# Another order of ScalarE and TensorE around the fourth group of tokens, one block's rows on two queues, and another order with idle transposes at the program's end

## The chip, the cores and the metric

The kernel runs on the eight cores of one Trainium2 chip, the same program on every core with other data. No core waits for another. The time of an execution is that of the slowest core, in microseconds (us); lower is better. Cores 0 to 3 are one die, 4 to 7 the other.

## The reference

One layer of a model on x (2 x 2048 x 256, float32), four steps, each with a layer norm in front and a residual sum behind:

```python
x = x + attn_a(layernorm(x))     # linear attention, 16 heads of 64, no softmax
x = x + ffn(layernorm(x))        # x @ weight.T + pooled(x) @ disha: one 256 x 256 matrix
x = x + attn_b(layernorm(x))     # causal softmax attention, 16 heads of 16, rotary embedding
x = x + ffn(layernorm(x))

# attn_b
q, k, v = rope(x @ wq + bq), rope(x @ wk + bk), x @ wv + bv
scores = where(causal, q @ k.T / sqrt(16), -inf)
out = softmax(scores) @ v @ wo + bo
```

## The kernel before, in words

Four cores share one of the two sequences. Each computes the first three norms and the keys and values for all 2048 tokens of its sequence, and softmax attention, W_o and the last ffn for its own 512 tokens. The tokens run in four groups of 512 (`g` = 0 to 3), each of four tiles of 128 tokens.

Every engine has a program written out by hand, with semaphores between them. On each engine instructions run in the order in which they stand, so an instruction that waits holds back all that stand behind it. TensorE is PE, VectorE DVE, ScalarE ACT, GpSimd POOL; SP only issues transfers, and ScalarE issues a few.

For each group, from the third norm on: VectorE takes the statistics (`after_ffn`), ScalarE makes the deviation with a square root (`deviation`), VectorE makes the scale and the shift from it (`scale_and_shift`), ScalarE normalizes four tiles (`third_norm`, the tile `xn3`), TensorE turns them (`turn_third`), ScalarE copies the turned tiles (`turned_third`), and TensorE makes five products, the items 0 to 4 of `keys_queries_values`: two of keys, one of queries, two of values, in two banks of PSUM in turn. ScalarE copies them out (`keys`, `queries`, `values`), and each product waits until the one two before it is copied. Then the rotary embedding follows: `swapped` on VectorE, `cosines`, `sines`, `rotated`, `rest` and `low` mostly on GpSimd, and `high` and `middle` on ScalarE, which split keys and queries into three bfloat16 parts. SP moves each part, as it is ready, into the stacked operands `kst` and `qst` by transfers of 256 KB and 64 KB.

The softmax needs a bound of each query's scores. TensorE makes bfloat16 scores for that (`bank_of_maxima`, line 1020) into two or three banks, and VectorE reduces each (line 774). The lists `EARLY`, `FIRST` and `SECOND` hold those that run while the last groups are made, `BESIDE` those beside the attention. `("rows", 0)` turns the maxima of block 0 into two rows for each head, which go by a transfer of 1 KB per head into the last two partitions of `qst`; the first scores wait for four of them (`m_first`).

The attention has 64 steps: `scores` on TensorE (line 1076), the exponential on ScalarE (line 643), a mask on GpSimd, `weigh` on TensorE (line 1092).

The end: after the last `weigh` (a bank named OV) VectorE copies the weighted values, TensorE turns them (`back`, line 1034), VectorE divides, TensorE turns the second half of the context (line 922), ScalarE copies it with a bias (line 650). Then TensorE multiplies with W_o twice, once with tokens along the columns for `x3T`, the operand of the last ffn (line 1230), and once with tokens along the partitions for the residual `xo` (line 940). VectorE adds the first to `x3T` (line 908), the second to `xo` (line 911), takes statistics, and scales the last ffn's product (line 899). SP writes the result.

Of the kernel before, what the change touches and what calls it, by code (L numbers as in the profile page):

```python
# [81 lines left out]
ROOM = 0  # L82
CLOSING = {("ctx", 0): -7, ("wo", 0): -4, ("turn", 0): -3, ("ffn", 0): 1, ("ctx", 1): 4, ("wo", 1): 6, ("turn", 1): 8}
# [76 lines left out]
def core_program(nc, ctx, io, out):  # L160
# [137 lines left out]
    def _(sp):  # L298
# [35 lines left out]
        for g in range(GROUPS):  # L334
            for p, ready in enumerate((hi_ok, mid_ok, low_ok)):
# [3 lines left out]
                for blk in range(NPROD):  # L339
                    rows = slice(blk, KROWS, NPROD)  # L340
# [125 lines left out]
    def _(act):  # L466
# [21 lines left out]
        def third_norm(g):  # L488
            e = LN[3, g]
            deviation(e)  # L490
# [92 lines left out]
        deviation(LN[2, 2])  # L583
        third_norm(0)
# [3 lines left out]
        deviation(LN[2, 3])  # L588
        third_norm(1)
# [8 lines left out]
        queries(1)  # L598
        third_norm(2)
# [3 lines left out]
        keys(2)  # L603
        middle(1)
        queries(2)
        third_norm(3)
        act.activation(sd[:, CLOSE, 1:2], eps[:, :], ACT.Exp).then_inc(table_ok, 1)
        turned_third(3)
        values(2)
        keys(3)  # L610
# [3 lines left out]
        for h in range(HG):  # L614
            act.dma_start(qst[KROWS:SROWS, h, 0:QB], m_row[:, 0, h * OT:(h + 1) * OT]).then_inc(m_first, 16)
# [39 lines left out]
    def _(dve):  # L655
# [213 lines left out]
        for item in EARLY[:2]:  # L869
            bank_of_maxima(item)  # L870
        swapped(2)
        for item in EARLY[2:]:
            bank_of_maxima(item)
# [3 lines left out]
        bank_of_maxima(("rows", 0))  # L877
        swapped(3)
        for item in SECOND:
            bank_of_maxima(item)  # L880
# [24 lines left out]
        dve.wait_ge(wo_ok, 1)  # L905
        for t in range(2):
            to = x3T[:, :, QB + t * P:QB + (t + 1) * P]
            dve.tensor_tensor(to, ps[:, TB, :].rearrange("p (c t) -> p c t", c=KC)[:, :, t * P:(t + 1) * P], to,
                              ALU.add).then_inc(x3_ok, 1)
        dve.wait_ge(wo_ok, 2)  # L910
        dve.tensor_tensor(xo[:, 2:4, :], ps[:, TB + 1, :].rearrange("p (t d) -> p t d", t=2), xo[:, 2:4, :], ALU.add).then_inc(x3_ok, 1)
        dve.wait_ge(x3_ok, 3)
        statistics(CLOSE, lambda j: xo[:, j, :], range(2, 4), CLOSE * GT + 2)
# [4 lines left out]
    def _(pe):  # L918
# [261 lines left out]
        for n in range(3, KQ_ITEMS):  # L1180
            for item in EARLY[2 * n - 6:2 * n - 4]:
                bank_of_maxima(item)
            keys_queries_values(2, (n,))
        turn_third(3)
        for n in range(3):
# [3 lines left out]
        keys_queries_values(3, (3,), [("rows", 0)])  # L1189
        for item in SECOND[:3]:  # L1190
            bank_of_maxima(item)
        keys_queries_values(3, (4,), SECOND[3:5])
        for item in SECOND[5:]:
# [111 lines left out]
```

## Time and profile before

| | us |
|---|---|
| median of 3 runs (lowest, highest) | 261.36 (260.7, 263.65) |
| the profiled execution | 260.9 |
| its span, slowest core (core 3) | 259.0 |
| spans of the eight cores | 255.4 to 259.0 |
| TensorE busy on core 3 | 233.6 (90%) |
| VectorE busy on core 3 | 168.2 (65%) |
| ScalarE busy on core 3 | 133.1 (51%) |

The profile is of one execution, and its busy times and rows are those of its slowest core where no other is named. The span goes from the first to the last instruction; the execution's own time is 1.9 us above it.

### The profile page before, as it was taken

The page shows a single profiled execution, that of the slowest core. Times are in us where ns is not written, and L with a number is a line of the kernel's source. Part 1 is how long each engine was busy: PE and PEld are TensorE (multiplying, and loading weights), DVE is VectorE, ACT ScalarE, POOL GpSimd, SP SyncE. Part 2 cuts the span into 40 slices and gives each one's busy share as a digit, 9 for nine tenths or more (in the row PEclk, how much of TensorE's full clock was granted, in tenths as well). Part 3 has the DMA queues.
Part 4 walks back from the last instruction along what each step waited for, and adds up shares of the span by engine and source line. Part 5 has one row for each costly group of instructions (what it writes and reads, how often), then busy time and mean ns, then how long its engine had stood idle before and what let it go on. Part 6 is the DMA issues. An engine that isn't in the chain of part 4 may idle for free.

```text
span 259.0 us, 6616 instructions; the slowest of 8 cores (255.4 to 259.0 us)
## 1 busy us (share of the span) xinstructions
PE 233.6 (90%) x2561; PEld 155.9 (60%) x2561; DVE 168.2 (65%) x433; ACT 133.1 (51%) x219; POOL 79.2 (31%) x104
## 2 busy tenths in 40 slices
PE   0899999999899997787899888999999999899865
PEld 0787588888577774444445455665555554676543
DVE  3631331879547996367789999979889887322134
ACT  4485230123663746743427444585676666467820
POOL 4001000000041457948968623362221221112200
PEclk9999999999999999999979999999999999999967
DMA  6999970000000826505504424000000000000011
GB/s 175 275 325 225 288 277 32 12 0 0 4 0 21 232 53 178 127 3 152 155 4 106 128 79 104 5 3 3 1 3 3 3 3 3 1 3 4 1 43 41
DMA packets 21121, 19.89 MB, mean 77 GB/s; under 512 B 8034, under 2 KB 20066, under 8 KB 20962
## 3 DMA queue, kind: packets, MB, share of 16 engines
q1 hardware_dynamic: 21018, 19.45, 27.0%
q8 instruction: 22, 0.36, 0.6%
q14 instruction: 9, 0.07, 0.1%
q10 hardware_dynamic: 72, 0.00, 0.0%
HBM read 10.37 MB, written 0.52 MB: 42 GB/s over the span
## 4 chain that ended last, share of the span: by engine, by line
PE 61%; DVE 22%; ACT 7%; issue 4%; DMA 3%; POOL 1%; SPq 0%; POOLq 0%; DVEq 0%; ACTq 0%
PE ps L940 11%; PE ps L1076 11%; PE ps L1092 10%; DVE pm L774 10%; PE ps L1020 10%; PE ps L1102 3%; PE ps L922 3%; PE ps L1155 3%; DMA x<-in_x 3%; PE ps L1116 3%; DVE region_p L739 2%; PE ps L993 1%; DVE ps L771 1%; ACT xn L495 1%; DVE region_p L751 1%
## 5 line engine op out<-in xcount | busy, mean ns | idle before, releaser
L643 ACT ACTIVATE region_p<-ps 128x1024 f32<-128x1024 f32 (+3 forms) x96 | 69.1, 772 | 46.7 <-PE ps L1076 46.6
L774 DVE TENSOR_REDUCE pm<-ps 128x1 f32<-128x512 f32 (+2 forms) x128 | 76.2, 633 | 14.3 <-PE ps L1020 11.5
L1020 PE MATMUL ps<-region_k,qst 96*32 96x512 bf16 (+3 forms) x640 | 49.7, 357 | 8.0 <-DVE pm L774 5.8
L446 POOL TENSOR_TENSOR region_p<-region_p,seen 128x128 int32<-128x128 int32 x64 | 28.6, 456 | 77.5 <-ACT region_p L643 77.2
L1092 PE MATMUL ps<-region_p,vu 128*17 128x256 f32 (+7 forms) x768 | 39.0, 322 | 0.5 <-ACT region_p L643 0.4
L1076 PE MATMUL ps<-qst,region_k 98*128 98x256 bf16 (+7 forms) x384 | 38.4, 242 | 0.5 <-ACT region_p L643 0.4
L1076 PEld LDWEIGHTS ps<-qst,region_k 98*128 98x128 bf16 x384 | 29.6, 97 | 12.4 <-issue 4.9
L1020 PEld LDWEIGHTS ps<-region_k,qst 96*32 96x32 bf16 x640 | 14.4, 95 | 26.5 <-DVE pm L774 15.6
L1092 PEld LDWEIGHTS ps<-region_p,vu 128*17 128x17 f32 x768 | 20.1, 98 | 16.3 <-issue 1.9
L399 POOL TENSOR_TENSOR region_p<-region_p,region_r 128x1024 f32<-128x1024 f32 x4 | 9.4, 2361 | 40.2 <-ACT region_p L512 40.2
L940 PE MATMUL ps<-wqkvo,region_t 128*128 128x256 f32 x80 | 20.9, 401 | 0.4 <-DVE region_t L799 0.4
L1102 PE MATMUL ps<-region_k 128*128 128x256 f32 (+1 forms) x64 | 13.2, 365 | 6.7 <-ACT region_k L554 6.0
L477 ACT ACTIVATE region_p<-ps 128x512 f32<-128x512 f32 x16 | 8.6, 586 | 16.8 <-PE ps L922 16.8
L940 PEld LDWEIGHTS ps<-wqkvo,region_t 128*128 128x128 f32 x80 | 14.9, 197 | 3.4 <-issue 1.2
L771 DVE CUSTOM_DVE_ANT_0 ps<-ps,masks 128x128 f32<-128x128 f32 (+3 forms) x32 | 15.7, 491 | 1.5 <-PE ps L1020 1.2
L1102 PEld LDWEIGHTS ps<-region_k 128*128 128x128 f32 x64 | 11.3, 214 | 8.3 <-issue 6.0
L993 PE MATMUL ps<-region_t,wqkvo 128*128 128x512 f32 x32 | 14.7, 598 | 1.4 <-ACT vu L520 1.4
L940 PE MATMUL ps<-weff,region_p 128*128 128x256 f32 x64 | 14.5, 380 | 0.0
L940 PE MATMUL ps<-m_sb,region_p 128*128 128x256 f32 x60 | 13.4, 379 | 0.0
L940 PEld LDWEIGHTS ps<-weff,region_p 128*128 128x128 f32 x64 | 11.9, 190 | 1.9 <-issue 0.4
L940 PEld LDWEIGHTS ps<-m_sb,region_p 128*128 128x128 f32 x60 | 11.3, 190 | 1.5
L428 POOL TENSOR_TENSOR hml<-region_p,hml 128x1280 bf16<-128x1280 f32 x4 | 11.4, 2858 | 2.5 <-ACT hml L535 2.5
(125 smaller groups left out, 286.5 us busy)
## 6 DMA issues: line engine op xcount, KB each, us to landing
region_k<-hml SPq DMA_DIRECT2D x24, 256.0 KB, 3.2
region_r<-in_rope SPq DMA_DIRECT2D x1, 2048.0 KB, 17.8
x<-in_x SPq DMA_DIRECT2D x3, 512.0 KB, 8.5
qst<-hml SPq DMA_DIRECT2D x24, 64.0 KB, 2.8
region_k<-in_wvT_a SPq DMA_DIRECT2D x1, 1024.0 KB, 13.7
region_k<-in_wkT_a SPq DMA_DIRECT2D x1, 1024.0 KB, 15.7
region_k<-in_woT_a SPq DMA_DIRECT2D x1, 1024.0 KB, 19.1
region_k<-in_wq_a SPq DMA_DIRECT2D x4, 256.0 KB, 11.0
```

The lines of the kernel that those rows point to most:

```text
L399: pool.tensor_tensor(kc[g % 2][:, :, 0:GTOK], kf[:, :, 0:GTOK], rope[:, 0:1, cols].to_broadcast([P, KC, GTOK]), ALU.mult).then_inc(cos_ok, 1)
L428: pool.tensor_tensor(hml[:, 2, :, :], kc[g % 2], hml[:, 1, :, :], ALU.subtract).then_inc(low_ok, 1)
L446: pool.tensor_tensor(tile, tile, seen[:, :].unsqueeze(1).to_broadcast([P, HG, OT]), ALU.mult).then_inc(hid_ok, 1)
L643: act.activation(prob[:, s % SLOTS_P, :, off:], ps[:, bank:bank + 2, :].rearrange("p b (h t) -> p (b h) t", t=QB)[:, :, off:], ACT.Exp, sc ...
L771: dve.tensor_tensor_reduce(bank[:, 0:keys], bank[:, 0:keys], mask_q[:, GTOK - keys:], 1.0, 3 * NEG, ALU.add, ALU.max, to).then_inc(mx_done, 1)
L774: dve.tensor_reduce(to, bank[:, 0:keys], AX.X, ALU.max).then_inc(mx_done, 1)
L940: last = pe.matmul(ps[:, bank, (j % 2) * D:(j % 2 + 1) * D], lhsT[:, c, j * P:(j + 1) * P], w[:, c, :], start=(c == chunks[0]), stop=(c == ...
L993: last = pe.matmul(ps[:, bank, :], wk[:, c, n * P:(n + 1) * P], xt[:, c, :], start=(c == 0), stop=(c == KC - 1))
L1020: last = pe.matmul(ps[h * COLS:(h + 1) * COLS, bank, 0:keys], qst[0:KROWS, u * HG + h, (j * GT + a) * OT:(j * GT + a + 1) * OT], kst[0:KRO ...
L1076: last = pe.matmul(to[:, off:], kst[:, u * HG + h, kb * P:(kb + 1) * P], qst[:, u * HG + h, half * QB + off:(half + 1) * QB], start=True, ...
L1092: last = pe.matmul(ps[h * COLS:h * COLS + VW, OV, off:QB], vu[:, kb, u * HG + h, :], prob[:, s % SLOTS_P, h, off:], start=(kb == 0), stop= ...
L1102: last = pe.matmul(ps[:, KB + c, c * P:D], tile[:, c * P:(c + 1) * P], tile[:, c * P:D], start=(g == 0 and j == 0), stop=(g == GROUPS - 1 ...
```

## The change

On ScalarE the deviation is taken out of `third_norm` and called ahead of it; for the fourth group it stands ahead of `middle(1)`, the norm ahead of `queries(2)`, and the load of the table for the exponential, which one small activation causes, goes behind `values(2)`. On VectorE all four early maxima stand ahead of `swapped(2)`, and two of `SECOND` ahead of `swapped(3)`. TensorE follows in the same order, with the fourth group's turn ahead of the last values product of the third. Of block 0's four row transfers two are issued by SP, in the middle of the third group's. At the end TensorE turns the identity four times at each of three places, into bank 1 that nothing reads any more, and the product by tokens stands ahead of the transposed one, which goes to bank OV.

```diff
+IDLE_TURNS = 4
 # SP, in the loop over the parts of a group
+                    if (g, p, blk) == (2, 0, 3):
+                        sp.wait_ge(mx_done, MAX_INDEX["rows", 0] + 1)
+                        for h in range(2, HG):
+                            sp.dma_start(qst[KROWS:SROWS, h, 0:QB], m_row[:, 0, h * OT:(h + 1) * OT]).then_inc(m_first, 16)
 # ScalarE
         def third_norm(g):
             e = LN[3, g]
-            deviation(e)
             act.wait_ge(nb_ok, GROUPS + g + 1)
...
+        deviation(LN[3, 2])
         third_norm(2)
         values(1)
         turned_third(2)
         high(1)
         keys(2)
+        deviation(LN[3, 3])
         middle(1)
+        third_norm(3)
         queries(2)
-        third_norm(3)
-        act.activation(sd[:, CLOSE, 1:2], eps[:, :], ACT.Exp).then_inc(table_ok, 1)
         turned_third(3)
         values(2)
+        act.activation(sd[:, CLOSE, 1:2], eps[:, :], ACT.Exp).then_inc(table_ok, 1)
         keys(3)
         queries(3)
         high(2)
         act.wait_ge(mx_done, MAX_INDEX["rows", 0] + 1)
-        for h in range(HG):
+        for h in range(2):
             act.dma_start(qst[KROWS:SROWS, h, 0:QB], m_row[:, 0, h * OT:(h + 1) * OT]).then_inc(m_first, 16)
 # VectorE
-        for item in EARLY[:2]:
+        for item in EARLY:
             bank_of_maxima(item)
         swapped(2)
-        for item in EARLY[2:]:
-            bank_of_maxima(item)
...
         bank_of_maxima(("rows", 0))
+        for item in SECOND[:2]:
+            bank_of_maxima(item)
         swapped(3)
-        for item in SECOND:
+        for item in SECOND[2:]:
             bank_of_maxima(item)
...
-        dve.wait_ge(wo_ok, 1)
+        for t in range(2):
+            dve.wait_ge(wo_ok, t + 1)
+            dve.tensor_tensor(xo[:, 2 + t, :], ps[:, TB + t, t * D:(t + 1) * D], xo[:, 2 + t, :], ALU.add).then_inc(x3_ok, 1)
+        dve.wait_ge(x3_ok, 2)
+        for j in range(2, 4):
+            dve.bn_stats(st[:, CLOSE, j, :], xo[:, j, :]).then_inc(stats, 1)
+        dve.wait_ge(wo_ok, 3)
         for t in range(2):
             to = x3T[:, :, QB + t * P:QB + (t + 1) * P]
-            dve.tensor_tensor(to, ps[:, TB, :]...
+            dve.tensor_tensor(to, ps[:, OV, :]...
-        dve.wait_ge(wo_ok, 2)
-        dve.tensor_tensor(xo[:, 2:4, :], ps[:, TB + 1, :].rearrange("p (t d) -> p t d", t=2), xo[:, 2:4, :], ALU.add).then_inc(x3_ok, 1)
-        dve.wait_ge(x3_ok, 3)
-        statistics(CLOSE, lambda j: xo[:, j, :], range(2, 4), CLOSE * GT + 2)
+        aggregate(CLOSE, range(2, 4), CLOSE * GT + 2)
 # TensorE
-        for n in range(3, KQ_ITEMS):
-            for item in EARLY[2 * n - 6:2 * n - 4]:
-                bank_of_maxima(item)
-            keys_queries_values(2, (n,))
+        for item in EARLY[:2]:
+            bank_of_maxima(item)
+        keys_queries_values(2, (3,))
+        for item in EARLY[2:]:
+            bank_of_maxima(item)
         turn_third(3)
+        keys_queries_values(2, (4,))
...
-        keys_queries_values(3, (3,), [("rows", 0)])
-        for item in SECOND[:3]:
+        keys_queries_values(3, (3,), [("rows", 0)] + SECOND[:2])
+        for item in SECOND[2:4]:
             bank_of_maxima(item)
-        keys_queries_values(3, (4,), SECOND[3:5])
-        for item in SECOND[5:]:
+        keys_queries_values(3, (4,))
+        for item in SECOND[4:]:
             bank_of_maxima(item)
...
+        def idle_turns():
+            for _ in range(IDLE_TURNS):
+                pe.transpose(ps[:, 1, 0:P], ident[:, :], ident[:, :])
+
         for s in range(len(STEPS) - PV_LAG, len(STEPS)):
             weigh(s)
+        idle_turns()
         bank_of_maxima(("back", len(BLOCKS) - 1))
+        idle_turns()
...
         transposes(0, 1, lambda j: vals[:, j, :], range(KC - 1, KC)).then_inc(c_tr, 1)
+        idle_turns()
         pe.wait_ge(c_sb, 1)
+        for t in range(2):
+            token_major(2 + t, TB + t, ctxT, wo, range(KC - 1, KC)).then_inc(wo_ok, 1)
         for c in range(KC):
-            last = pe.matmul(ps[:, TB, c * QB:(c + 1) * QB], ...
+            last = pe.matmul(ps[:, OV, c * QB:(c + 1) * QB], ...
         last.then_inc(wo_ok, 1)
-        for j in range(2, 4):
-            last = token_major(j, TB + 1, ctxT, wo, range(KC - 1, KC))
-        last.then_inc(wo_ok, 1)
-        for j in range(2, 4):
-            pe.wait_ge(x3_ok, j - 1)
-            token_major(j, MB + j % 2, x3T, weff).then_inc(ff_ok, 1)
+        for t in range(2):
+            pe.wait_ge(x3_ok, 3 + t)
+            token_major(2 + t, MB + t, x3T, weff).then_inc(ff_ok, 1)
```

ScalarE between the third group's keys and the fourth's stood as follows before (505 keys, 535 `middle`, 512 queries, 470 the deviation, 495 the norm, 607 the table load and its activation, 477 the copy of turned tiles, 520 values):

```order
L505 ACTIVATE region_p<-ps,biases 128x512 x2
L535 ACTIVATE hml<-region_p 128x1280
L512 ACTIVATE region_p<-ps,biases 128x128 x2
L470 ACTIVATE sd<-mv,eps 128x4
L495 ACTIVATE xn<-x,nb,rs 128x256 x4
L607 ACT_TABLE_LOAD
L607 ACTIVATE sd<-eps 128x1
L477 ACTIVATE region_t<-ps 128x2x256 x2
L520 ACTIVATE vu<-ps 128x32x16 x2
```

and stands so now, with other line numbers for the same operations:

```order
L510 ACTIVATE region_p<-ps,biases 128x512 x2
L476 ACTIVATE sd<-mv,eps 128x4
L540 ACTIVATE hml<-region_p 128x1280
L500 ACTIVATE xn<-x,nb,rs 128x256 x4
L517 ACTIVATE region_p<-ps,biases 128x128 x2
L483 ACTIVATE region_t<-ps 128x2x256 x2
L525 ACTIVATE vu<-ps 128x32x16 x2
L618 ACT_TABLE_LOAD
L618 ACTIVATE sd<-eps 128x1
```

The deviation moved up past `middle`, the norm past the queries, and the table load down past the turned tiles and the values.

TensorE at the same place before (1020 and 1025 the early maxima, 940 the values products, 922 the fourth group's turn, 993 its first keys):

```order
L940 MATMUL ps<-wqkvo,region_t 128x256 x4
L1020 MATMUL ps<-region_k,qst 32x384 x4
L1025 MATMUL ps<-hide_q,ident_b 32x128 x4
L1020 MATMUL ps<-region_k,qst 32x512 x4
L1025 MATMUL ps<-hide_q,ident_b 32x128 x4
L940 MATMUL ps<-wqkvo,region_t 128x256 x4
L922 MATMUL ps<-ident,xn 128x128 x8
L993 MATMUL ps<-region_t,wqkvo 128x512 x2
```

and now:

```order
L952 MATMUL ps<-wqkvo,region_t 128x256 x4
L1032 MATMUL ps<-region_k,qst 32x384 x4
L1037 MATMUL ps<-hide_q,ident_b 32x128 x4
L1032 MATMUL ps<-region_k,qst 32x512 x4
L1037 MATMUL ps<-hide_q,ident_b 32x128 x4
L934 MATMUL ps<-ident,xn 128x128 x8
L952 MATMUL ps<-wqkvo,region_t 128x256 x4
L1005 MATMUL ps<-region_t,wqkvo 128x512 x2
```

The turn and the second values product changed places.

TensorE's last instructions from the last `weigh` on, before:

```order
L1092 MATMUL ps<-region_p,vu 17x32 x4
L1034 MATMUL ps<-ident,region_r 128x128 x2
L922 MATMUL ps<-ident,region_r 128x128 x2
L1230 MATMUL ps<-region_t,wqkvo 128x256 x2
L940 MATMUL ps<-wqkvo,region_t 128x256 x2
L940 MATMUL ps<-weff,region_t 128x256 x4
```

and now:

```order
L1104 MATMUL ps<-region_p,vu 17x32 x4
L1237 MATMUL ps<-ident 128x128 x4
L1046 MATMUL ps<-ident,region_r 128x128 x2
L1237 MATMUL ps<-ident 128x128 x4
L934 MATMUL ps<-ident,region_r 128x128 x2
L1237 MATMUL ps<-ident 128x128 x4
L952 MATMUL ps<-wqkvo,region_t 128x256 x2
L1253 MATMUL ps<-region_t,wqkvo 128x256 x2
L952 MATMUL ps<-weff,region_t 128x256 x4
```

Three times four turns of the identity (line 1237) were added, and the two products with W_o changed places.

## Rows read from the trace of the kernel before

**Rows 1.** Spans and mean granted TensorE clock, three of the eight cores.

```profile
core 3: 259.0 us, clock 0.979
...
core 5: 258.2 us, clock 0.986
...
core 7: 255.4 us, clock 1.000
```

**Rows 2.** The page's chain that ended last, shares of the span.

```profile
PE 61%; DVE 22%; ACT 7%; issue 4%; DMA 3%; POOL 1%; SPq 0%; POOLq 0%; DVEq 0%; ACTq 0%
```

**Rows 3.** Timeline of TensorE, core 3: start, us, operation, [idle before, releaser].

```profile
99.47 1.99 PE L940 MATMUL ps<-wqkvo,region_t 128*128 128x256 f32 x8
103.08 0.35 PE L1020 MATMUL ps<-region_k,qst 96*32 96x384 bf16 x4 [1.62 <-DVE pm L774]
...
108.07 1.96 PE L993 MATMUL ps<-region_t,wqkvo 128*128 128x512 f32 x4 [1.40 <-ACT vu L520]
...
124.13 0.83 PE L1076 MATMUL ps<-qst,region_k 98*128 98x256 bf16 x8
```

**Rows 4.** Timeline of ScalarE, core 3; ACTq is its transfers.

```profile
100.04 1.27 ACT L535 ACTIVATE hml<-region_p 128x1280 bf16<-128x1280 f32 x1 [1.06 <-POOL region_p L422]
...
101.72 0.29 ACT L470 ACTIVATE sd<-mv,eps 128x4 f32<-128x4 f32 x1
102.87 2.08 ACT L495 ACTIVATE xn<-x,nb,rs 128x256 f32<-128x256 f32 x4 [0.86 <-DVE nb L701]
104.96 1.28 ACT L607 ACT_TABLE_LOAD   x1
...
118.33 3.15 ACTq L615 DMA_DIRECT2D qst<-m_row  x4
```

**Rows 5.** Timeline of VectorE, core 3.

```profile
99.27 0.38 DVE L665 BATCH_NORM_AGGREGATE mv<-st 128x2 f32<-128x6 f32 x4
...
102.26 0.58 DVE L701 TENSOR_SCALAR nb<-mv,rs 128x1 f32<-128x1 f32 x4
102.75 0.61 DVE L774 TENSOR_REDUCE pm<-ps 128x1 f32<-128x128 f32 x2
```

**Rows 6.** Timelines of GpSimd (`low(1)`) and of SP's queue, core 3.

```profile
101.39 2.61 POOL L428 TENSOR_TENSOR hml<-region_p,hml 128x1280 bf16<-128x1280 f32 x1 [1.38 <-ACT hml L535]
...
119.03 0.60 SPq L342 DMA_DIRECT2D region_k<-hml  x1
```

**Rows 7.** Timeline of TensorE at the end, core 3.

```profile
246.57 0.25 PE L1092 MATMUL ps<-region_p,vu 128*17 128x32 f32 x8 [0.17 <-POOL region_p L446]
...
248.48 0.69 PE L922 MATMUL ps<-ident,region_r 128*128 128x128 f32 x2 [0.62 <-DVE region_r L790]
```

**Rows 8.** Windows of core 3: busy us PE, PEld, DVE, ACT, POOL; clock; DMA share; GB/s.

```profile
65.00:69.00 4.00, 3.10 (x25) 2.49 (x24) 2.78 (x12) 2.54 (x6) 0.00 (x0) 1.00 0.02 6
130.00:132.00 2.00, 1.85 (x24) 0.74 (x20) 1.60 (x4) 0.00 (x0) 2.00 (x3) 0.50 0.00 0
250.00:252.00 2.00, 2.00 (x5) 1.59 (x6) 0.15 (x1) 0.00 (x0) 0.00 (x0) 0.50 0.38 131
```

**Rows 9.** Timeline of TensorE at the end, core 7.

```profile
244.97 0.25 PE L1092 MATMUL ps<-region_p,vu 128*17 128x32 f32 x8 [0.17 <-POOL region_p L446]
...
246.89 0.44 PE L922 MATMUL ps<-ident,region_r 128*128 128x128 f32 x2 [0.63 <-DVE region_r L790]
247.89 1.13 PE L1230 MATMUL ps<-region_t,wqkvo 128*128 128x256 f32 x4 [0.56 <-ACT region_t L650]
248.86 1.03 PE L940 MATMUL ps<-wqkvo,region_t 128*128 128x256 f32 x4
249.72 1.89 PE L940 MATMUL ps<-weff,region_t 128*128 128x256 f32 x8
```

**Rows 10.** Timeline of VectorE at the end, core 7.

```profile
249.06 0.75 DVE L908 TENSOR_TENSOR region_t<-ps,region_t 128x256 f32<-128x256 f32 x2 [1.24 <-PE ps L1230]
...
252.25 0.88 DVE L899 SCALAR_TENSOR_TENSOR region_r<-ps,rs,region_r 128x256 f32<-128x256 f32 x2
```

More of the change, by code:

```diff
@@ L583, in _ @@
         deviation(LN[2, 2])
+        deviation(LN[3, 0])
         third_norm(0)
@@ L588, in _ @@
         deviation(LN[2, 3])
+        deviation(LN[3, 1])
         third_norm(1)
@@ L903, in _ @@
         finish(0, lambda t: ff_first[:, t, :])
-        dve.wait_ge(wo_ok, 1)
+        for t in range(2):
[5 more added lines that the diff above has]
+        dve.wait_ge(wo_ok, 3)
         for t in range(2):
             to = x3T[:, :, QB + t * P:QB + (t + 1) * P]
-            dve.tensor_tensor(to, ps[:, TB, :].rearrange("p (c t) -> p c t", c=KC)[:, :, t * P:(t + 1) * P], to,
+            dve.tensor_tensor(to, ps[:, OV, :].rearrange("p (c t) -> p c t", c=KC)[:, :, t * P:(t + 1) * P], to,
                               ALU.add).then_inc(x3_ok, 1)
-        dve.wait_ge(wo_ok, 2)
-        dve.tensor_tensor(xo[:, 2:4, :], ps[:, TB + 1, :].rearrange("p (t d) -> p t d", t=2), xo[:, 2:4, :], ALU.add).then_inc(x3_ok, 1)
-        dve.wait_ge(x3_ok, 3)
-        statistics(CLOSE, lambda j: xo[:, j, :], range(2, 4), CLOSE * GT + 2)
+        aggregate(CLOSE, range(2, 4), CLOSE * GT + 2)
         finish(1, lambda t: ps[:, MB + t, t * D:(t + 1) * D])
@@ L1220, in _ @@
                 first_tile(FIRST_TILE[s + 1])
+        def idle_turns():
+            for _ in range(IDLE_TURNS):
+                pe.transpose(ps[:, 1, 0:P], ident[:, :], ident[:, :])
         for s in range(len(STEPS) - PV_LAG, len(STEPS)):
             weigh(s)
+        idle_turns()
         bank_of_maxima(("back", len(BLOCKS) - 1))
+        idle_turns()
         pe.wait_ge(mx_done, len(MAX_ORDER))
         transposes(0, 1, lambda j: vals[:, j, :], range(KC - 1, KC)).then_inc(c_tr, 1)
+        idle_turns()
         pe.wait_ge(c_sb, 1)
+        for t in range(2):
+            token_major(2 + t, TB + t, ctxT, wo, range(KC - 1, KC)).then_inc(wo_ok, 1)
         for c in range(KC):
-            last = pe.matmul(ps[:, TB, c * QB:(c + 1) * QB], wo[:, KC - 1, c * P:(c + 1) * P], ctxT[:, KC - 1, QB:],
+            last = pe.matmul(ps[:, OV, c * QB:(c + 1) * QB], wo[:, KC - 1, c * P:(c + 1) * P], ctxT[:, KC - 1, QB:],
                              start=True, stop=True)
         last.then_inc(wo_ok, 1)
-        for j in range(2, 4):
-            last = token_major(j, TB + 1, ctxT, wo, range(KC - 1, KC))
-        last.then_inc(wo_ok, 1)
-        for j in range(2, 4):
-            pe.wait_ge(x3_ok, j - 1)
-            token_major(j, MB + j % 2, x3T, weff).then_inc(ff_ok, 1)
+        for t in range(2):
+            pe.wait_ge(x3_ok, 3 + t)
+            token_major(2 + t, MB + t, x3T, weff).then_inc(ff_ok, 1)
 def tokens_of(c):
```

## The prediction

> **What bounds the kernel now.** I looked first at the cores' spans [rows 1], since the time is that of the slowest core, then at the chain of waits for the engine that carries the end, then at the stretch of the program that each edit touches, engine by engine. The clock column is the first thing to see: core 7 ran all its matmuls at 2.4 GHz (clock 1.000) and took 255.4 us; core 3 had 0.979 and took 259.0; core 5 lies between. So some 3.6 us separate equal programs. The chain belongs mostly to TensorE, with VectorE second [rows 2].
>
> Two stretches matter. The first is 99 to 108 us, where the third group of tokens gives place to the fourth. TensorE stands idle twice there: 1.62 us, put down to VectorE's maxima, and 1.40 us, put down to ScalarE's copy of the values [rows 3]. Behind both stands ScalarE's order [rows 4]: it idles 1.06 us for GpSimd, does `middle(1)` and `queries(2)`, only then the deviation of the fourth group's norm (101.72), waits 0.86 us until VectorE has made the shift from it, normalizes (2.08 us), loads a table (1.28 us) and only then copies turned tiles and values. VectorE had the statistics ready at 99.65 (99.27 + 0.38) but the shift at 102.84, and its maxima stand behind the shift in its queue [rows 5].
>
> The second is the end. After its last `weigh` core 3 needs 259.0 - (246.57 + 0.25) = 12.2 us, core 7 only 255.4 - (244.97 + 0.25) = 10.2 us [rows 1, 7, 9]. Two transposes that take 0.44 us on core 7 take 0.69 us on core 3, and its granted clock at 250 to 252 us is 0.50, 1.2 GHz [rows 7, 8, 9]. Ahead of the fall TensorE did short pieces of work between waits of 0.17 to 0.62 us [rows 7]. So 2.0 us of core 3's lateness is the clock at the end. The other 1.6 us (246.8 against 245.2) was lost earlier; a spell at 0.50 around 130 us [rows 8] is part of it.
>
> **The change part by part.** *The fourth group.* I walk it through on core 3's times. The deviation now stands ahead of `middle(1)`: the statistics end at 99.65, so it runs about 99.7 to 100.0, inside the 1.06 us of idle time that ends at 100.04; it costs nothing there. If another core's statistics came later, each tenth would delay `middle(1)` by a tenth. From ScalarE's deviation to the end of the shift it took 102.84 - 101.72 = 1.12 us before, so the shift is there at about 100.8 instead of 102.84, and the first two maxima follow at once, 0.6 us, to 101.4 [rows 5]. TensorE's values product ends at 99.47 + 1.99 = 101.46 [rows 3]: the 1.62 us wait goes.
>
> Next late: `third_norm(3)` runs behind `middle(1)`, 101.25 to 103.3, and `queries(2)` behind it (some 0.5 us, the time between `middle(1)`'s end and the deviation before [rows 4]), to 103.8, which is 2.0 us later than before. Who waits for `queries(2)`? GpSimd's cosines of that group, but GpSimd is in `low(1)` until 101.39 + 2.61 = 104.00 anyway [rows 6]; VectorE's `swapped(2)`, which is moved behind all four early maxima; and the second values product on TensorE, whose bank it frees. TensorE is at the turn of the fourth group at about 102.0 (two maxima, some 0.55 us, behind 101.46). The turn needs two normalized tiles at a time, there at 102.3 and 103.3: waits of about 0.3 and 0.5 us. It ends at 103.8, as the bank comes free; the values product takes 1.99 us, to 105.8. ScalarE meanwhile copies the turned tiles and the first values by 105.3. So the keys of the fourth group start at about 105.8 instead of 108.07 [rows 3]: **2.2 us gained**. The table load is now behind the values, about 106.4 to 107.7, while TensorE runs the first keys product to 107.8; it is covered by some 0.1 us, and without that cover the keys' copy, and what waits for it, would be late by at most its 1.28 us [rows 4]. As bounds on the whole: 3.0 us (both waits gone) and 0 (all of it comes back as a wait for the norm).
>
> *The second unit's maxima and block 0's rows.* The two first maxima of `SECOND` go ahead of the second half of a values product, and VectorE reduces them before `swapped(3)`. TensorE then waits about 0.7 us for the rows where the half product stood, and no longer 1.2 us for the shuffle, but the last four maxima stand together and wait for VectorE. By the same walk TensorE reaches the first scores within 0.1 us of where it was. I count 0, with bounds of -0.5 and +0.5 us. The rows' four transfers took ScalarE 3.15 us to issue [rows 4], now 1.6 us; this frees `values(3)` and `middle(2)` by over a microsecond, and neither is late. The other two transfers sit on SP's queue behind four transfers of `high(2)`; the last of them is issued at 119.03 [rows 6], so the rows go out at about 119.7 to 120.9, ahead of 118.33 + 3.15 = 121.48 on ScalarE before. Two transfers of the group go out 1.2 us later; then SP waits for `middle(2)` anyway. Cost 0; if the rows landed late, each microsecond after 124.13, the first scores [rows 3], would be one lost.
>
> After that VectorE and TensorE release each other in turn, so the 2.2 us should hold to the end.
>
> *The turns of the identity.* Three times four transposes, into a bank whose scores are long read. Two transposes take 0.44 us from start to last end and 24 of them 3.10 us, 0.13 each [rows 8, 9]; four take the array some 0.5 us. The waits that they fill are 0.56 to 0.63 us [rows 9]. At 2.4 GHz they cost 0 to 0.1 us each; at 1.2 GHz (0.69 us for two) about 0.3 us each. What they may bring is the clock. Evidence: at 65 to 69 us TensorE did nothing but transposes with gaps between, 3.10 us busy of 4, and the clock stayed 1.00 [rows 8]. With the turns the end has the same look. I count **2.0 us**, the difference between the two cores' ends; bounds 0 - 0.9 (three times 0.3 lost) and 2.0.
>
> The Trainium skill speaks against this edit: "TensorE: Matmul & The Clock Gate", Part 4, says that a transpose in transpose mode does not count as activity of the array in the way a matmul does. By it the clock would fall as before, and the sum would lose the 2.0 us; the 65 to 69 us row does not look like it.
>
> *W_o by tokens first.* On core 7 the two token products (1.03 us) now run ahead of the transposed ones (1.13 us) [rows 9]; VectorE adds and takes statistics of its tokens while TensorE does the transposed ones, which then start `x3T`'s two adds (0.75 us) [rows 10] some 0.8 us later than before. The last product so starts at about 250.6 instead of 249.72, takes 1.89 us, to 252.5, and the two last scale operations, which began at 252.25 [rows 10], end 0.2 us earlier than before, the second one bound by the product. At 1.2 GHz, where the products are longer, it is about even. **0.2 us**, bounds -0.3 and +0.4.
>
> **The sum** on the profiled execution: span 259.0 - 2.2 - 2.0 - 0.2 = 254.6; the execution took 260.9, 1.9 above its span, so 256.5. The median of the runs, 261.36, is 0.46 above that execution, which would make 257.0; a slowest core without core 3's earlier loss would be up to 1.6 us better, 254.9. I take **256.4 us**.
>
> **The rivals.** (a) *The turns do not hold the clock*, on all cores or on one in a bad phase; the slowest core decides, so one suffices. Then core 3 ends at 246.8 - 2.2 + 12.2 + 0.3 = 257.1, the time is 259.0. For it: TensorE did transposes between the waits before, too, and the clock fell all the same. Against: the row at 65 to 69 us. The skill's rule gives this case. (b) *The middle's gain does not arrive*: the turn now stands ahead of the values product, and TensorE waits for the norm what it waited for the maxima; with the end's gains alone 256.5 + 2.2 = 258.7. For: the norm and `queries(2)` follow each other on one engine. Against: the walk leaves 0.8 us of waits out of 3.0. (c) *Slower, by the clock*: the spells at 1.2 GHz come more often, as in the spell at 130 us. Each costs up to 1.6 us ahead of the end and 2.0 at the end; with the end's spell back (259.0) and two more on the slowest core, 259.0 + 2 x 1.6 = 262.2, slower than 261.36 from the second one on. Against: the new order leaves TensorE fewer waits, not more.
>
> **How the numbers follow.** Forecast 0.60; (a) 0.23; (b) 0.12; (c) 0.05. The range goes from 255.0 (no earlier loss) to 259.2, which holds (a) and (b). One per cent, about what a measurement of this kernel can tell, is 2.6 us: below 258.75 is faster. That is the forecast, under half of (a), as its time lies at the bound, and half of (b): 0.60 + 0.10 + 0.06, with a little more for the forecast's better side: 0.77; the same 0.18; slower 0.05.
>
> **What would show it.** In the changed profile: no wait of over 0.6 us on TensorE between 99 and 106 us, and the fourth group's keys starting near 105.8; the deviation ahead of `middle(1)`; first scores near 121.9 instead of 124.13; all eight cores at clock 1.00 after the last `weigh`, 10.0 us from there to the end; spans within some 1.5 us of each other. It is wrong if a new wait stands before the turn or the first scores, if the clock falls at the end on any core, or if the turns end after the copy that they are to cover.

## The result and the profile after

| | before | changed |
|---|---|---|
| median of the runs, us | 261.36 | 261.7 |
| ratio of the undisturbed runs, without one of 261.7 us (95% interval) | 1 | 0.9937 (0.9913 to 0.9961) |
| undisturbed cores: mean span, us (before: on the three chips of the experiments) | 257.21 to 257.55 | 255.98 |
| of those, cores at 2.4 GHz throughout: mean span, us | 255.72 to 256.08 | 254.90 |

In 11 of the 23 runs of the changed kernel, and in nearly all runs of the experiments below that keep its new middle (in none of the 23 of before beside it, 2 of 14 of `end_only`, none of 12 of `fill_before`), some cores show a granted clock of 0.81 through more than half of the program and take 17 us or more longer; such runs and cores are left out of every comparison here, so that by the medians of all runs nothing is gained, and several experiments have no ratio, or (`fill`, `rows_act`, `spread`) only one of 1.05 to 1.06 from such runs, and are read by cores. The change makes the kernel faster by 0.63% (0.39 to 0.87), 259.7 us instead of 261.36. The forecast was 256.4 us, range 255.0 to 259.2, and faster by over 1%: both missed.

The profiled execution has six undisturbed cores. Two of them, with span and mean clock, against [rows 1]:

```profile
core 0: 256.4 us, clock 0.993
...
core 3: 254.3 us, clock 1.000
```

TensorE of core 3, around the fourth group and at the first scores, against [rows 3] (934 is the turn, 952 the values, 1005 the keys, 1032 the maxima, 1088 the scores):

```profile
99.55 1.99 PE L952 MATMUL ps<-wqkvo,region_t 128*128 128x256 f32 x8
101.48 0.35 PE L1032 MATMUL ps<-region_k,qst 96*32 96x384 bf16 x4
...
102.54 0.63 PE L934 MATMUL ps<-ident,xn 128*128 128x128 f32 x4 [0.38 <-ACT xn L500]
103.52 0.63 PE L934 MATMUL ps<-ident,xn 128*128 128x128 f32 x4 [0.35 <-ACT xn L500]
104.03 1.97 PE L952 MATMUL ps<-wqkvo,region_t 128*128 128x256 f32 x8
105.83 1.88 PE L1005 MATMUL ps<-region_t,wqkvo 128*128 128x512 f32 x4
108.61 0.50 PE L1032 MATMUL ps<-region_k,qst 96*32 96x512 bf16 x8 [0.90 <-DMA qst<-hml]
...
110.30 1.98 PE L1005 MATMUL ps<-region_t,wqkvo 128*128 128x512 f32 x4
112.22 0.56 PE L1032 MATMUL ps<-region_k,qst 96*32 96x512 bf16 x8
...
122.58 0.83 PE L1088 MATMUL ps<-qst,region_k 98*128 98x256 bf16 x8
```

The waits of 1.62 and 1.40 us are gone, two of 0.38 and 0.35 us for the norm have come, and the keys start at 105.83 instead of 108.07: the walk said 105.8. But a new wait of 0.90 us, for transfers into `qst`, stands ahead of the maxima that follow the first keys product. The first scores come at 122.58, 1.55 us earlier than before, not 2.2.

Core 0 at the same place:

```profile
108.98 0.47 PE L1032 MATMUL ps<-region_k,qst 96*32 96x512 bf16 x8 [1.19 <-DMA qst<-hml]
...
110.17 0.72 PE L1032 MATMUL ps<-region_k,qst 96*32 96x512 bf16 x8 [0.66 <-DVE pm L783]
...
110.93 3.37 PE L1005 MATMUL ps<-region_t,wqkvo 128*128 128x512 f32 x4
114.23 0.56 PE L1032 MATMUL ps<-region_k,qst 96*32 96x512 bf16 x8
```

The wait is 1.19 us here, a second one of 0.66 us for VectorE follows (the kernel before had that one too, 0.69 us), and the keys product behind both takes 3.37 us instead of core 3's 1.98. Core 0's windows show why (columns as in [rows 8]):

```profile
110.00:112.00 2.00, 1.82 (x14) 0.91 (x15) 1.34 (x4) 0.00 (x0) 1.86 (x2) 0.58 0.00 0
112.00:114.00 2.00, 2.00 (x4) 0.62 (x2) 0.00 (x0) 0.00 (x0) 1.20 (x1) 0.56 0.04 8
...
250.00:252.00 2.00, 1.24 (x6) 0.76 (x5) 1.96 (x7) 0.00 (x0) 0.00 (x0) 1.00 0.23 81
```

Right behind the two waits the granted clock falls to half. From the first row behind the transfers' wait to the maxima behind the keys product core 0 needs 114.23 - 108.98 = 5.25 us, core 3 112.22 - 108.61 = 3.61: the spell costs 1.64 us. At the end, where core 3 had 0.50 before, the clock is 1.00.

ScalarE of core 3, against [rows 4] (476 the deviation, 540 `middle`, 500 the norm, 624 the rows' transfers):

```profile
99.78 0.30 ACT L476 ACTIVATE sd<-mv,eps 128x4 f32<-128x4 f32 x1 [0.72 <-DVE mv L674]
100.14 1.27 ACT L540 ACTIVATE hml<-region_p 128x1280 bf16<-128x1280 f32 x1
101.32 2.06 ACT L500 ACTIVATE xn<-x,nb,rs 128x256 f32<-128x256 f32 x4
...
106.64 1.28 ACT L618 ACT_TABLE_LOAD   x1
...
116.98 1.85 ACTq L624 DMA_DIRECT2D qst<-m_row  x2
```

The deviation lies in idle time, `middle(1)` starts at 100.14 as it did at 100.04, and the norm follows with no wait. VectorE has the shift ready by 100.90, against [rows 5]:

```profile
99.37 0.38 DVE L674 BATCH_NORM_AGGREGATE mv<-st 128x2 f32<-128x6 f32 x4
...
100.32 0.58 DVE L710 TENSOR_SCALAR nb<-mv,rs 128x1 f32<-128x1 f32 x4
100.82 0.61 DVE L783 TENSOR_REDUCE pm<-ps 128x1 f32<-128x128 f32 x2
```

GpSimd's `low(1)` and SP's queue, against [rows 6]: the last of the second group's low parts is issued at 104.83, and the two rows that SP now issues go out at 118.34.

```profile
101.49 2.61 POOL L434 TENSOR_TENSOR hml<-region_p,hml 128x1280 bf16<-128x1280 f32 x1 [1.38 <-ACT hml L540]
...
104.83 0.61 SPq L350 DMA_DIRECT2D qst<-hml  x1
...
118.34 1.39 SPq L345 DMA_DIRECT2D qst<-m_row  x2
```

The view of the transfers between 99 and 110 us gives their size and the median time from issue to landing:

```profile
qst<-hml SPq DMA_DIRECT2D x5, 64.0 KB, 3.6
```

104.83 + 3.6 = 108.4: that is where the new wait ends (the last of the five takes 3.6 us by itself, too), and it starts from `low(1)`'s end at 104.10. The chain from there on (GpSimd's low part, SP's issue, landing) holds nothing that the change made earlier; the last issue was at 104.63 before, 0.2 us earlier than now. Before, the same maxima began at 108.07 + 1.9 = 110.0, behind everything, and so the transfers never showed.

The end on core 3, TensorE (1237 the turns, 1253 the transposed product) and VectorE, against [rows 9, 10] of core 7:

```profile
243.88 0.25 PE L1104 MATMUL ps<-region_p,vu 128*17 128x32 f32 x8 [0.17 <-POOL region_p L452]
244.07 0.66 PE L1237 MATMUL ps<-ident 128*128 128x128 f32 x4
...
245.80 0.44 PE L934 MATMUL ps<-ident,region_r 128*128 128x128 f32 x2 [0.19 <-DVE region_r L799]
...
246.80 1.13 PE L952 MATMUL ps<-wqkvo,region_t 128*128 128x256 f32 x4
247.77 1.03 PE L1253 MATMUL ps<-region_t,wqkvo 128*128 128x256 f32 x4
249.56 1.99 PE L952 MATMUL ps<-weff,region_t 128*128 128x256 f32 x8 [0.77 <-DVE region_t L923]
```

```profile
251.59 0.48 DVE L908 SCALAR_TENSOR_TENSOR region_r<-ps,rs,region_r 128x256 f32<-128x256 f32 x1 [0.31 <-PE ps L952]
```

From the end of the last `weigh` to the first product with W_o it takes 246.80 - 244.13 = 2.67 us, on core 7 before 247.89 - 245.22 = 2.67: the turns cost nothing. From there to the span's end it takes 7.5 us, as before: the order of the two products gives nothing. The end takes 10.0 to 10.3 us, now on every undisturbed core.

### The profile page after: what moved, and what is told of

Same layout as the page of the kernel before. It is cut to its first block, busy times and chain, and to the rows that moved or that the text cites. A ratio compares the mean times of both kernels' runs of the same rounds, so it can differ in the third digit from the quotient of the medians.

```text
span 273.9 us, 6641 instructions; the slowest of 8 cores (254.3 to 273.9 us)
## 1 busy us (share of the span) xinstructions
PE 253.6 (93%) x2573; PEld 163.7 (60%) x2573; DVE 170.8 (62%) x434; ACT 133.4 (49%) x219; POOL 79.2 (29%) x104
## 4 chain that ended last, share of the span: by engine, by line
PE 72%; DVE 15%; ACT 5%; issue 4%; DMA 3%; POOL 1%; SPq 0%; DVEq 0%; ACTq 0%; POOLq 0%
PE ps L1088 13%; PE ps L1104 13%; PE ps L1032 13%; PE ps L952 12%; DVE pm L783 6%; PE ps L1114 5%; PE ps L934 3%; PE ps L1167 3%; PE ps L1128 3%; DMA qst<-hml 2%; DVE region_p L760 1%; PE ps L1011 1%; PE ps L1005 1%; DVE region_p L756 1%; PE ps L1046 1%
## 5 line engine op out<-in xcount | busy, mean ns | idle before, releaser
L1032 PE MATMUL ps<-region_k,qst 96*32 96x512 bf16 (+3 forms) x640 | 54.8, 401 | 6.2 <-DVE pm L783 4.0
L1104 PE MATMUL ps<-region_p,vu 128*17 128x256 f32 (+7 forms) x768 | 45.4, 363 | 0.3 <-ACT region_p L652 0.2
L1088 PE MATMUL ps<-qst,region_k 98*128 98x256 bf16 (+7 forms) x384 | 44.3, 265 | 0.1
L1088 PEld LDWEIGHTS ps<-qst,region_k 98*128 98x128 bf16 x384 | 32.9, 106 | 15.7 <-issue 5.9
L1104 PEld LDWEIGHTS ps<-region_p,vu 128*17 128x17 f32 x768 | 21.8, 107 | 21.6 <-ACT region_p L652 2.3
L952 PE MATMUL ps<-wqkvo,region_t 128*128 128x256 f32 x80 | 21.5, 413 | 0.3 <-DVE region_t L808 0.2
L1114 PEld LDWEIGHTS ps<-region_k 128*128 128x128 f32 x64 | 11.9, 225 | 7.8 <-issue 6.4
L1005 PE MATMUL ps<-region_t,wqkvo 128*128 128x512 f32 x32 | 16.2, 646 | 0.0
```

The lines of the kernel that those rows point to most:

```text
L952: last = pe.matmul(ps[:, bank, (j % 2) * D:(j % 2 + 1) * D], lhsT[:, c, j * P:(j + 1) * P], w[:, c, :], start=(c == chunks[0]), stop=(c == ...
L1005: last = pe.matmul(ps[:, bank, :], wk[:, c, n * P:(n + 1) * P], xt[:, c, :], start=(c == 0), stop=(c == KC - 1))
L1032: last = pe.matmul(ps[h * COLS:(h + 1) * COLS, bank, 0:keys], qst[0:KROWS, u * HG + h, (j * GT + a) * OT:(j * GT + a + 1) * OT], kst[0:KRO ...
L1088: last = pe.matmul(to[:, off:], kst[:, u * HG + h, kb * P:(kb + 1) * P], qst[:, u * HG + h, half * QB + off:(half + 1) * QB], start=True, ...
L1104: last = pe.matmul(ps[h * COLS:h * COLS + VW, OV, off:QB], vu[:, kb, u * HG + h, :], prob[:, s % SLOTS_P, h, off:], start=(kb == 0), stop= ...
L1114: last = pe.matmul(ps[:, KB + c, c * P:D], tile[:, c * P:(c + 1) * P], tile[:, c * P:D], start=(g == 0 and j == 0), stop=(g == GROUPS - 1 ...
```

## The experiments

Each ran beside the kernel before on the same chip; `end_only`, `middle_only`, `no_turns` and `keys_first` shared one chip, `fill`, `old_wo`, `rows_act` and `spread` a second, `fill_before` and `again` a third. The table holds undisturbed cores over all runs of a kernel: their number, the share with no spell at 1.2 GHz (mean clock at least 0.998), with about one (0.99 to 0.998) and with more (below 0.99: several, or one that lasts longer, as on core 5 of the kernel before, whose only spell goes from about 247.5 to 254 us), and the mean spans, of all of them and of those without a spell. The chip of the changed kernel's own runs is not on record; the others are best compared with before on their own chip; its row has the three chips in the order just given.

| kernel | cores | none / one / more | mean span | without a spell |
|---|---|---|---|---|
| before, three chips | 128; 86; 136 | .37/.34/.30; .30/.24/.45; .37/.35/.29 | 257.55; 257.42; 257.21 | 256.08; 255.72; 255.79 |
| changed; `again` | 146; 54 | .43/.42/.15; .39/.48/.13 | 255.98; 255.58 | 254.90; 254.32 |
| `end_only` | 104 | .62/.36/.02 | 256.75 | 255.98 |
| `middle_only` | 34 | .15/.53/.32 | 256.78 | 255.16 |
| `no_turns` | 42 | .26/.43/.31 | 256.70 | 254.94 |
| `keys_first` | 50 | .88/.12/0 | 254.16 | 253.86 |
| `fill` | 28 | .96/.04/0 | 254.54 | 254.50 |
| `old_wo` | 32 | .22/.69/.09 | 255.76 | 254.36 |
| `rows_act` | 24 | .33/.38/.29 | 256.00 | 254.16 |
| `spread` | 30 | .27/0/.73 | 256.60 | 253.35 |
| `fill_before` | 96 | .84/.11/.04 | 256.17 | 255.84 |

Where the spells lie, from windows of 2 us over the undisturbed cores of each profiled execution (cores with a window below 0.9 there, of how many; falls behind the last product are not counted):

| kernel | 104 to 107 | 110 to 115 | at the end, 246 to 254 | elsewhere |
|---|---|---|---|---|
| before | 0 of 8 | 0 | 5 | 1 (130) |
| `middle_only` | 0 of 8 | 5 | 5 | 1 (130) |
| changed; `again` | 0 of 6; 0 of 4 | 4; 2 | 0; 0 | 0; 0 |
| `no_turns` | 0 of 6 | 5 | 1 | 2 (157) |
| `old_wo`; `rows_act` | 0 of 6; 0 of 4 | 2; 1 | 0; 0 | 1 (156); 0 |
| `keys_first`; `fill` | 0 of 2; 0 of 4 | 0; 0 | 0; 0 | 0; 0 |
| `end_only` | 2 of 8 | 0 | 0 | 0 |
| `fill_before` | 0 of 8 | 0 | 0 | 2 (157) |
| `spread` | 0 of 6 | 0 | 0 | 5 (120 to 134) |

**The end alone, the middle alone.** `end_only` is the kernel before with the turns and the new order of W_o; `middle_only` is the changed kernel with the end of before.

```diff
 # end_only: the kernel before, and
+        idle_turns()
         bank_of_maxima(("back", len(BLOCKS) - 1))
+        idle_turns()
...
 # middle_only: the changed kernel, and
-        idle_turns()
         bank_of_maxima(("back", len(BLOCKS) - 1))
-        idle_turns()
...
```

> The kernel before with the new end alone (turns of the identity, W_o by tokens first). Theory 1 (the turns hold the clock at the end; the order of W_o is worth nothing): no core falls to 1.2 GHz after the last weigh, the end takes 10.2 us on every core instead of up to 12.2, and the slowest core gains 1.5 to 2 us: a ratio of 0.992 to 0.995. Theory 2 (turns in transpose mode do not hold it): the clock falls on some cores as before, ratio 0.999 to 1.003.

> The changed kernel with the end of before. Theory 1 (the fourth group's gain is eaten by a wait for the second group's part transfers at the first FIRST maximum, 0.9 to 1.4 us, and by a spell at 1.2 GHz right behind it that costs 1.6 us on most cores): first FIRST near 108.6, 1.3 us earlier than before, first scores at 122.6 on cores without the spell and after 124 on cores with it; ratio 0.998 to 1.004. Theory 2 (the middle brings its 2.2 us and the end nothing): ratio 0.990 to 0.993.

`end_only` has a ratio of 0.9964 (0.9936 to 0.9991), some 0.9 us, less than the 1.5 to 2 us expected. No core of it falls at the end, and the share without a spell rises from .37 to .62; without a spell its cores are as long as before's (255.98 against 256.08). So the end's whole gain is the clock. Two of its eight cores fall elsewhere, behind the wait of 1.6 us that the fourth group had from the start; TensorE of core 6 (944 the values product, 1.99 us elsewhere):

```profile
103.88 0.35 PE L1024 MATMUL ps<-region_k,qst 96*32 96x384 bf16 x4 [1.64 <-DVE pm L775]
...
104.60 3.45 PE L944 MATMUL ps<-wqkvo,region_t 128*128 128x256 f32 x8
```

`middle_only` gives no ratio; its one undisturbed run took 261.21 us, where the median of before on that chip is 261.51. Its profiled execution has both kinds of spell, on core 0 one behind the new wait and one at the end, as these windows show; its cores without a spell, only five, have about the changed kernel's length (255.16 against 254.90).

```profile
112.00:114.00 2.00, 2.00 (x4) 0.67 (x2) 0.54 (x2) 0.00 (x0) 2.00 (x1) 0.50 0.03 8
...
250.00:252.00 2.00, 2.00 (x5) 1.64 (x6) 0.00 (x0) 0.00 (x0) 0.00 (x0) 0.50 0.38 130
```

**No turns.** The changed kernel, with W_o's new order but no turns.

```diff
-IDLE_TURNS = 4
+IDLE_TURNS = 0
```

> The changed kernel without the idle turns (IDLE_TURNS = 0), W_o by tokens first kept. Theory 1: cores fall to 1.2 GHz at the end again and need up to 12.2 us from the last weigh; 1.5 to 2 us slower than the changed kernel, a ratio of 0.999 to 1.003 to the kernel before. Theory 2: as the changed kernel, 0.992 to 0.996.

The share without a spell is .26 against .43 and .39, and one of six profiled cores falls at the end; without a spell the span is 254.94 against 254.90. The loss of 1.5 to 2 us that I expected does not show: the mean span is 0.7 us longer (256.70 against 255.98). By itself that is weak, since most of its spells lie at 110 to 115 us. All profiled executions together are clearer: without turns 11 of 22 undisturbed cores fall at the end (before, `middle_only`, `no_turns`), with turns none of 48. The new order of W_o is not what does it: `old_wo` below has the turns and the old order, and none of its six cores falls; and the ten falls of before and `middle_only` all begin before the first product with W_o has ended, so before the order can matter (on core 3 of before near 248.3 us, that product from 249.74). The turns are what holds the clock.

**The wait at the first maxima.** `keys_first` puts both keys products ahead of the maxima that need the second group's transfers. `fill` leaves the wait and turns the identity in it.

```diff
 # keys_first
-        for n in range(3):
-            keys_queries_values(3, (n,))
-            for item in FIRST[0:4] if n == 0 else FIRST[2 + 2 * n:4 + 2 * n]:
-                bank_of_maxima(item)
+        keys_queries_values(3, (0, 1))
+        for item in FIRST[0:4]:
+            bank_of_maxima(item)
+        keys_queries_values(3, (2,))
+        for item in FIRST[4:8]:
+            bank_of_maxima(item)
 # fill: ahead of FIRST's maxima, behind the first keys product
+            if n == 0:
+                for _ in range(6):
+                    pe.transpose(ps[:, 1, 0:P], ident[:, :], ident[:, :])
```

> The changed kernel with both keys products of the fourth group ahead of the first four FIRST maxima, so that TensorE has 1.9 us of work while the part transfers land. Theory 1: no wait for a transfer at FIRST, no spell at 1.2 GHz at 111 to 114 us on most cores, first scores 0.3 to 0.7 us earlier than in the changed kernel; ratio 0.985 to 0.990. If the spell has another cause than the waits there (theory 3), it stays, and the ratio is that of the changed kernel, 0.992 to 0.995.

> The changed kernel with six more turns of the identity between the fourth group's first keys product and the first FIRST maximum, in the wait for the part transfers. The wait stays (the transfers land when they land), so cores at full clock take what they take in the changed kernel, 254.9 us. Theory 1 (the spell at 1.2 GHz at 111 to 114 us comes from the waits there): with the turns it goes from most cores, and cores at full clock are 0.7 and more of the undisturbed ones instead of 0.43; their mean span falls by some 0.6 us, ratio 0.988 to 0.992. Theory 3 (it has another cause, such as the bfloat16 maxima themselves): as many spells as in the changed kernel, ratio 0.992 to 0.996.

TensorE of core 0 in `keys_first`:

```profile
105.98 3.60 PE L1005 MATMUL ps<-region_t,wqkvo 128*128 128x512 f32 x8
109.50 0.46 PE L1032 MATMUL ps<-region_k,qst 96*32 96x512 bf16 x8
...
122.21 0.83 PE L1088 MATMUL ps<-qst,region_k 98*128 98x256 bf16 x8
```

The maxima start at 109.50 without a wait. The share without a spell is .88 (`middle_only` and `no_turns` on the same chip: .15 and .26). Those cores take 253.86 us, 2.2 us less than before on that chip, where `again` below gains 1.5 on its own: the price of the wait is some 0.75 us by this, and without it the 2.2 us of the prediction arrive. The one undisturbed run took 258.05 us, against a median of 261.51 before. `fill`, core 0:

```profile
108.13 0.82 PE L1204 MATMUL ps<-ident 128*128 128x128 f32 x6
109.63 0.47 PE L1033 MATMUL ps<-region_k,qst 96*32 96x512 bf16 x8 [0.68 <-DMA qst<-hml]
...
111.32 1.98 PE L1006 MATMUL ps<-region_t,wqkvo 128*128 128x512 f32 x4
```

The wait ends for the same transfers, 0.68 us of it still idle, but the keys product takes 1.98 us, and .96 of the cores have no spell (`old_wo` and `rows_act` on the same chip, with the wait unfilled: .22 and .33). The second wait, for VectorE, stays in both kernels (0.69 and 0.66 us on core 0). The spell thus comes from TensorE's idleness in the transfers' wait; wait and spell are two separate losses. Both are read by cores, and the sample of `fill` is small.

**Parts that I had counted at little.** `old_wo` has the old order of W_o and keeps the turns, `rows_act` issues all four rows on ScalarE, `spread` puts both keys products first and distributes the maxima over the later products. `again` is the changed kernel once more.

```diff
 # old_wo: the transposed product first again
-        for t in range(2):
-            token_major(2 + t, TB + t, ctxT, wo, range(KC - 1, KC)).then_inc(wo_ok, 1)
         for c in range(KC):
-            last = pe.matmul(ps[:, OV, ...
+            last = pe.matmul(ps[:, TB, ...
         last.then_inc(wo_ok, 1)
+        for j in range(2, 4):
+            last = token_major(j, TB + 1, ctxT, wo, range(KC - 1, KC))
...
 # rows_act
-        for h in range(2):
+        for h in range(HG):
             act.dma_start(qst[KROWS:SROWS, h, 0:QB], m_row[:, 0, ...
 # spread
+        keys_queries_values(3, (0, 1))
+        for n in range(2):
+            for item in FIRST[2 * n:2 * n + 2]:
+                bank_of_maxima(item)
+            if n == 0:
+                keys_queries_values(3, (2,))
+        keys_queries_values(3, (3,), FIRST[4:6])
...
```

> The changed kernel with the order of W_o of before, the idle turns kept. Theory 1 (the order of W_o moves the wait from the statistics to the last product and is worth nothing): cores at full clock within 0.1 us of the changed kernel's 254.9, from the last weigh to the end 10.0 to 10.2 us. The prediction's step (0.2 us gained): 255.1.

> The changed kernel with all four row transfers of block 0 on ScalarE again. If the two queues are worth nothing (as the prediction has it): first scores within 0.1 us of the changed kernel's, 122.6 on a core at full clock. If the four issues on ScalarE would now be late (3.15 us from about 116.9, then 2 us to land, 122.1 and later): first scores 0.2 to 1 us later, with a wait ahead of them.

> The version with both keys products first, and the FIRST maxima spread between the fourth group's other products so that a product fills each wait for VectorE; the rows of block 0 turned between the two halves of the last values product. Theory 1: the waits of 0.69 and 0.58 us for VectorE go; first scores 0.3 to 0.8 us earlier than with the keys first alone (122.2), cores at full clock 253.1 to 253.6. Rival: VectorE is the bound of that stretch (eight reductions, the rows, the shuffle, eight more: 11.4 us from 110.0), the waits only move to SECOND, and the first scores come at 122.2 as before.

> The changed kernel once more, on the same chip as the version with the filled waits. Cores at full clock 1.1 to 1.3 us below those of before on this chip, fewer than half of the undisturbed cores at full clock; ratio 0.991 to 0.996. If the filled waits alone are the better version, that one's ratio is below it.

`old_wo` without a spell takes 254.36 us, the changed kernel 254.90 and 254.32: the order is worth nothing that can be seen on its seven cores. `rows_act` takes 254.16, and no wait stands ahead of its first scores: nor are the two queues. `again` gains 1.5 us without a spell (254.32 against 255.79), a little more than the 1.1 to 1.3 expected, and .39 of its cores are without one; it gives no ratio. `spread` has the shortest cores of all where no spell comes (253.35, as expected), but 73% of its cores have one that lasts, here on core 1 from about 121 to 134 us:

```profile
124.00:128.00 4.00, 3.79 (x51) 1.38 (x48) 3.25 (x7) 1.14 (x2) 3.21 (x4) 0.50 0.55 148
```

Their mean is 257.79, about that of a changed core in the column "more" (257.88; `again` 257.61). On core 1 the fall comes right behind a wait of 1.54 us for VectorE that ends at 120.35; whether that wait starts it was not tried.

**The old order, its waits filled.** The kernel before with the new end and eight turns, into a bank free at that time, in each of TensorE's three longest waits (1.62, 1.40 and 1.2 us). Nothing else moves.

```diff
+        def fill_turns():
+            for _ in range(8):
+                pe.transpose(ps[:, TB + 1, 0:P], ident[:, :], ident[:, :])
         for n in range(3, KQ_ITEMS):
+            if n == 4:
+                pe.wait_ge(x2_ok, TILES)
+                fill_turns()
...
         turn_third(3)
+        fill_turns()
...
-        for item in SECOND[:3]:
+        for item in SECOND[:2]:
+            bank_of_maxima(item)
+        fill_turns()
+        for item in SECOND[2:3]:
             bank_of_maxima(item)
```

> The kernel before with the new end and, in its three waits of 1.62, 1.40 and 1.22 us around the fourth group, eight turns of the identity each into bank 3, which nothing reads then; no instruction of before is moved. Theory 1 (the waits of TensorE cost twice: themselves and a spell at 1.2 GHz behind them): the waits stay, cores at full clock take 256.0 us as before, but nearly all undisturbed cores are at full clock, against 0.37 before and 0.62 with the new end alone; the slowest core gains some 3 us, ratio 0.986 to 0.991. Rival: the spells move to other waits; as the new end alone, ratio 0.996.

The ratio is 0.9945 (0.9919 to 0.9971), the median 259.48 against 260.86. TensorE of core 3:

```profile
101.58 1.04 PE L1187 MATMUL ps<-ident 128*128 128x128 f32 x8
103.36 0.35 PE L1025 MATMUL ps<-region_k,qst 96*32 96x384 bf16 x4 [0.74 <-DVE pm L776]
...
106.78 1.04 PE L1187 MATMUL ps<-ident 128*128 128x128 f32 x8
108.33 1.95 PE L998 MATMUL ps<-region_t,wqkvo 128*128 128x512 f32 x4 [0.52 <-ACT vu L522]
```

The waits end where they ended, and the keys start at 108.33 as at 108.07 before; only the spells have become rarer (.84 without one, .37 before, .62 with the new end alone). The expected 0.986 to 0.991 was missed; two of the eight profiled cores now fall near 157 us. With the new end the filled waits are worth as much as the whole change in the time of the slowest core: the intervals of the two ratios overlap nearly in full. The mean core of `again`, on the same chip, is still 0.6 us shorter (255.58 against 256.17), and what the fills add to the new end is shown by the spells alone, as `end_only`'s interval overlaps, too.

## Why the prediction was wrong

**The fourth group's 2.2 us (missed).** The walk held at each step up to the keys: deviation inside the idle time, shift at 100.9 (I said 100.8), waits of 0.38 and 0.35 us for the norm (0.3 and 0.5), keys at 105.83 (105.8). It stopped there, and the step that failed is the sentence that the 2.2 us "should hold to the end". The next instruction but one needs the second group's low parts, whose landing the change does not move; those maxima began at 109.95 before and can begin at 108.61 at the earliest now, a gain of 1.3 us where the walk had 2.2. What I checked for every wait that I removed, who is late next, I did not check for the maxima behind the first keys. The wait costs 0.90 to 1.43 us on the profiled cores, and `keys_first` takes it away. Without a spell the cores gain 1.5 us in `again` (255.79 to 254.32 on one chip) and 0.8 to 1.2 in the first runs (254.90 against 255.72 to 256.08), where the sum had 2.2 + 0.2. My bounds of 3.0 and 0 hold that; the value was too high by about one microsecond.

**The clock behind that wait (missed).** I argued against rival (c) that "the new order leaves TensorE fewer waits". It does, but the one that it makes is where four of six profiled cores fall to 1.2 GHz, at 1.6 us each. The old waits, which were as long or longer (1.62 and 1.40), are followed by no spell in the profile of before, and the first of them on two of eight cores in that of `end_only`. So a wait's length alone does not tell whether the clock falls: of the changed cores the one with the longest wait, 1.43 us, did not fall. What decides between cores stays open.

**The turns (right as a mechanism, too large as a term).** The clock holds at the end on every undisturbed core with turns, 48 cores in nine profiled executions, where five of eight fell before; rival (a) is refuted. The sentence of the Trainium skill ("TensorE: Matmul & The Clock Gate", Part 4) by which such transposes do not count in the way that matmuls do does not agree with these runs: none of the 48 cores fell. The turns cost nothing, as bounded. But the term of 2.0 us was the difference between two cores, and the time is that of the slowest of eight, each with several chances of a spell. `end_only` measures about 0.9 us: once the end holds, a core that fell elsewhere is the slowest.

**W_o by tokens first (missed, small).** 0, not 0.2 us. The last product begins 2.76 us behind W_o's first (I said 2.7), but takes 1.99 us instead of 1.89, and the last scale waits 0.31 us for it.

**`SECOND`'s order and the rows (right).** From the keys to the first scores it takes 122.58 - 105.83 = 16.75 us, before 16.06; without the new wait of 0.90 that is 0.2 us less, inside the bounds of 0.5. No run takes `SECOND`'s order out by itself. The rows do not show.

**The sum.** How the slowest of eight arises can be worked out from the table as an estimate: in the changed kernel 15% of the cores are in the column "more", at about 257.8 us, so at least one such core is among eight with a chance of 1 - 0.85^8 = 73%; 257.8 + 1.9 = 259.7, and 259.7 was measured. In `end_only` 36% have one, at 258.0: 259.9, and the median of its undisturbed runs is 259.93. In `fill_before` it is 1 - 0.84^8 = 75% for at least one, at 257.7: 259.6, measured 259.48. Of the 3.3 us between forecast and result about 1.1 is what the cores without a spell gained too little (the transfers' wait, and W_o's 0.2); about 1.3 is that the slowest core now has 257.8 - 254.9 = 2.9 us of spells, where I had left it core 3's 1.6. Where the second spell of such a core lies is not shown: none of the ten undisturbed profiled cores of this kernel has two. The last microsecond has no cause of its own that I could show: part of it is that my yardstick, core 7 with 255.4 us, was better than the mean core without a spell (255.8 to 256.1). Rival (b), the gain that does not arrive, was half true, but for another reason than the norm; rival (c)'s more frequent spells came in one place and went in another.

## What to carry to other kernels

When a walk gains time on one engine, go on with it through the next instructions that wait for something that the change does not move, transfers above all: what can come only 1.3 us earlier cannot give 2.2. Where the time is the slowest of several cores and each may lose a spell of clock, count the places where one can fall and the share of cores that do, from several executions, instead of taking one core's loss as the gain; and ask of every new wait of TensorE what the clock does behind it. An unavoidable wait can be filled with turns of a matrix into an unused bank, which here cost nothing: the old order with turns in its waits and at its end gained as much as the whole change.

## What the runs showed of the hardware

A wait of about one microsecond (0.95 to 1.34 on the four cores), with one of some 0.66 us close behind it, was followed by a stretch at 1.2 GHz, worth some 1.6 us, on four of six cores, and turns of the identity in the first wait prevented that (no profiled core of four fell, and .96 of all had no spell). By the same turns the clock stayed at 2.4 GHz on all of 48 cores (without them on 11 of 22) over an end in which TensorE has otherwise pieces of 0.25 to 0.44 us between waits. A spell can also last: in `spread` the granted clock stayed at half from about 121 to 134 us on core 1.
